# Attention scores computed on the 32 rows of their head, straight from stacked q and k

**Profiler page.** The page is one execution under the profiler, slowest core; times in us unless marked ns, Lnnn a source line. Parts: engine busy times, 40 slices in busy tenths (PEclk is TensorE's granted clock), DMA queues, the critical chain, the costliest instruction groups (busy, mean ns, idle before and its releaser), DMA issues.

```text
span 674.1 us, 12777 instructions
## 1 busy us (share of the span) xinstructions
PE 528.2 (78%) x3440; PEld 364.6 (54%) x3441; DVE 451.7 (67%) x979; ACT 359.5 (53%) x675; POOL 307.1 (46%) x658
## 2 busy tenths in 40 slices
PE   0601699999943899999999999998631599999960
PEld 0501588888842454445444544442331488888860
DVE  4699366666632888888888888881338466566645
ACT  1350355555521137888888888889410255555530
POOL 4373588888842112222222233111320478888840
PEclk9999999999985559999999999999855599999995
DMA  8660011111113343544455444410121011111106
GB/s 270 209 196 1 24 44 47 44 46 44 47 37 87 80 89 83 130 116 102 111 114 116 99 105 118 113 37 24 49 81 44 24 37 48 42 44 47 43 32 187
DMA packets 110375, 54.07 MB, mean 80 GB/s; under 512 B 72896, under 2 KB 96832, under 8 KB 110336
## 3 DMA queue, kind: packets, MB, share of 16 engines
q1 hardware_dynamic: 105216, 43.10, 25.3%
q0 software_dynamic: 5120, 10.50, 5.3%
HBM read 30.89 MB, written 22.68 MB: 79 GB/s over the span
## 4 chain that ended last, share of the span: by engine, by line
PE 52%; DVE 21%; issue 8%; POOL 8%; DMA 6%; ACT 3%; SPq 1%; POOLq 0%; DVEq 0%; ACTq 0%
PE S L1223 10%; PE PVB L1251 8%; PE MISC L1203 8%; DVE mx L1057 6%; PE ST L1236 4%; PE ST L1195 4%; POOL big L544 3%; PE S L1187 2%; PE S L1189 2%; PE ST L1189 2%; PE S L1188 2%; PE ST L1187 2%; PE ST L1188 2%; POOL y_tok L554 2%; DMA big<-x_tok,row_now 2%
## 5 line engine op out<-in xcount | busy, mean ns | idle before, releaser
L1057 DVE TENSOR_REDUCE mx<-S 128x1 f32<-128x512 f32 x256 | 170.9, 683 | 34.4 <-PE S L1223 32.6
L731 ACT ACTIVATE big<-ST 128x1024 f32<-128x1024 f32 x128 | 130.4, 1021 | 26.0 <-PE ST L1236 24.2
L1223 PE MATMUL S<-stack,qz 128*128 128x512 f32 x256 | 123.7, 491 | 8.1 <-DVE mx L1057 3.0
L1203 PE MATMUL MISC<-w_exp,stack 128*128 x640 | 95.8, 292 | 2.7 <-DVE big L1006 2.7
L997 DVE TENSOR_TENSOR big<-ST,big 128x512 f32<-128x512 f32 x80 | 55.3, 692 | 61.3 <-ACT big L703 46.1
L1223 PEld LDWEIGHTS S<-stack,qz 128*128 128x128 f32 x256 | 51.9, 204 | 78.5 <-DVE mx L1057 47.5
L544 POOL DMA_INDIRECT big<-x_tok,row_now x80 | 80.3, 1004 | 13.6 <-issue 13.6
L554 POOL DMA_INDIRECT y_tok<-big,row_now x80 | 79.9, 999 | 12.6 <-issue 9.7
L1203 PEld LDWEIGHTS MISC<-w_exp,stack 128*128 128x128 f32 x640 | 81.2, 189 | 3.5 <-issue 3.5
L1236 PE MATMUL ST<-stack,kz 128*128 128x512 f32 x256 | 82.5, 405 | 0.6 <-ACT big L731 0.2
L1000 DVE TENSOR_TENSOR stack<-ST,stack 128x512 fp32r<-128x512 f32 x80 | 55.4, 692 | 25.2 <-ACT stack L707 25.2
(11 more groups left out here) (164 smaller groups left out, 869.6 us busy)
## 6 DMA issues: line engine op xcount, KB each, us to landing
stack<-qk_hop SPq DMA_DIRECT2D x16, 512.0 KB, 4.0
qk_hop<-qk_hl SPq DMA_DIRECT2D x96, 64.0 KB, 2.0
big<-in_w_gate_up SPq DMA_DIRECT2D x8, 512.0 KB, 5.0
x_tok<-xn_v SPq DMA_DIRECT2D x4, 1024.0 KB, 6.8
att_hop<-o_sb SPq DMA_DIRECT2D x16, 256.0 KB, 4.2
qz<-qk_hop SPq DMA_DIRECT2D x64, 48.0 KB
big<-in_w_down SPq DMA_DIRECT2D x8, 256.0 KB, 5.4
yg<-y_tok SPq DMA_DIRECT2D x16, 128.0 KB, 2.2
```

The costliest lines, as they stand in the source:

```text
L731: act.activation(prob[:, cp, b, :, :].rearrange("p c s -> p (c s)"), ST[k % 2][:, :], ACT.Exp, scale=HD ** -0.5).then_inc(a_exp, 1)
L1057: dve.tensor_reduce(mx[:, c % 2, u:u + 1], SB[u % 2][:, :], X, ALU.max).then_inc(a_max, 1)
L1203: ins = pe.matmul(y_p, src[:, r, P * k:P * (k + 1)], flat[:, ds(w_down + (2048 + 256 * k), 2 * D)], start=(k == 0 and part == 0), stop=(k ...
L1223: pe.matmul(SB[u % 2][:, :], qz[:, b, P * ch:P * (ch + 1)], k_st(r), start=True, stop=True).then_inc(a_s, 1)
```

**Timings so far.**

| what | value |
|---|---|
| time, median of 3 runs | 675.0 us (674.2 to 675.18) |
| profiled execution: span | 674.1 us (its own time is recorded only as this span, first to last instruction) |
| TensorE matmul busy | 528.2 us (78%) |
| VectorE busy | 451.7 us (67%) |
| ScalarE busy | 359.5 us (53%) |
| GpSimd busy | 307.1 us (46%) |
| mean granted TensorE clock | 0.911 of full speed |
| row maxima, 256 of them | 170.9 us of VectorE |
| exponentials, 128 | 130.4 us of ScalarE |
| scores for the maxima, 256 | 123.7 us of TensorE, mean 491 ns |
| scores, 256 | 82.5 us of TensorE, mean 405 ns |
| copies of k, 64 | 40.0 us of ScalarE, mean 625 ns |
| DMA fills of q, 64 | 48 KB each |

**Task.**

```python
def _L0_attn_ref(x, Wqkv, bqkv, Wo, bo):
    ...
    qkv = x @ Wqkv.T + bqkv
    qkv = qkv.reshape(B, H, S, 3 * hd)
    q, k, v = jnp.split(qkv, 3, axis=-1)
    scores = jnp.einsum('bhsd,bhtd->bhst', q, k) * (1.0 / math.sqrt(hd))
    attn = jax.nn.softmax(scores, axis=-1)
    vals = jnp.einsum('bhst,bhtd->bhsd', attn, v)
    vals = vals.reshape(B, S, D)
    return vals @ Wo.T + bo
...
x = x + 0.5 * _L0_ffn_ref(_layernorm(x, axis=-1), L0_ffn_W_gate, L0_ffn_We_gate, L0_ffn_We_in, L0_ffn_We_out)
x = x + _L0_attn_ref(_layernorm(x, axis=-1), L0_attn_Wqkv, L0_attn_bqkv, L0_attn_Wo, L0_attn_bo)
x = x + 0.5 * _L0_ffn_ref(_layernorm(x, axis=-1), L0_ffn_W_gate, L0_ffn_We_gate, L0_ffn_We_in, L0_ffn_We_out)
```

**Patch.** Both copies and their semaphores go. The matmuls take as both operands the 24 or 25 rows of their head in `stack`, so that they use 32 of the array's rows, at row 32b. The zeros that a DMA writes once to `x_tok` come from `stack`. The two waits of `max_write` change places.

```diff
--- before.py
+++ after.py
@@ -93,8 +93,6 @@
         big = sb("big", [P, 8192])
         stack = sb("stack", [P, 4096], f32r)
         xn_v = sb("xn_v", [P, TILES * D])
-        qz = sb("qz", [P, NB, S], f32r)
-        kz = sb("kz", [P, NB, S], f32r)
         xT_split = sb("xT_split", [P, 512], f32r)
         w_small = sb("w_small", [P, 4 * D + E])
         w_qk = sb("w_qk", [P, 2, 2, D], f32r)
@@ -212,7 +210,7 @@
 
         x_loaded, small_loaded, w_raw = sem("x_loaded"), sem("small_loaded"), [sem(f"w_raw{i}") for i in range(4)]
         init_ready, zeroed, hop_init = sem("init_ready"), sem("zeroed"), sem("hop_init")
-        a_qz, a_kz, v_ones = [sem(f"a_qz{b}") for b in range(NB)], sem("a_kz"), sem("v_ones")
+        v_ones = sem("v_ones")
         const_ready, pool_step = sem("const_ready"), sem("pool_step")
         w_hi_done, w_lo_dve, w_lo_pool = sem("w_hi_done"), sem("w_lo_dve"), sem("w_lo_pool")
         LO_DVE, LO_POOL = (0, 1, 7), (2, 3, 4, 5, 6)
@@ -317,7 +315,7 @@
             sp.wait_ge(init_ready, 2)
 
             sp.dma_start(x_tok[0:PADS, :].rearrange("(n p) d -> p n d", p=P),
-                         kz[:, 0:2, :].rearrange("p a (b d) -> p (a b) d", d=D).bitcast(f32)).then_inc(zeroed, 16)
+                         stack[:, 3072:4096].rearrange("p (a d) -> p a d", d=D).bitcast(f32)).then_inc(zeroed, 16)
             publish(sp, 0)
             for e in range(4, E):
                 expert_weights(e)
@@ -377,20 +375,12 @@
                 sp.dma_start(stack[:, 1024 * r:1024 * (r + 1)].rearrange("p (k s) -> p k s", k=2).bitcast(f32),
                              qk_hop[c % 2].rearrange("k p s -> p k s")).then_inc(a_stacked[r], 16)
 
-            def fill_qz(it, c, b):
-
-                n = tile_no(it, c)
-
-                wait(sp, a_s, n * 16 + NC * b - 12)
-                sp.dma_start(qz[32 * b:32 * b + KROWS, b, :].bitcast(f32), qk_hop[c % 2, 0, 32 * b:32 * b + KROWS, :])\
-                    .then_inc(a_qz[b], 16)
-
             def max_write(it, c):
 
 
+                sp.wait_ge(a_negm, tile_no(it, c) + 1)
                 if it is not None or c > 0:
                     sp.wait_ge(a_mrow[(c - 1) % 4], quarter_no(it, c - 1) * 64 + 64)
-                sp.wait_ge(a_negm, tile_no(it, c) + 1)
                 sp.dma_start(max_hop, neg_m[:, :].bitcast(f32)).then_inc(a_mhop, 16)
 
             def max_read(it, c):
@@ -420,8 +410,6 @@
 
             def turn(it, c):
                 ok = lambda n: it is not None or 0 <= n < TILES
-                if ok(c + 2):
-                    fill_qz(it, c + 2, 3)
                 if ok(c + 5):
                     results(it, c + 5)
                 if ok(c + 3):
@@ -434,13 +422,8 @@
                     qk_read(it, c + 3)
                 if ok(c - 1):
                     out_write(it, c - 1)
-                if ok(c + 3):
-                    fill_qz(it, c + 3, 0)
-                    fill_qz(it, c + 3, 1)
                 if ok(c - 1):
                     out_read(it, c - 1)
-                if ok(c + 3):
-                    fill_qz(it, c + 3, 2)
 
             results(None, 0)
             for_turns(sp, turn)
@@ -491,8 +474,7 @@
                 if f == 0:
                     pool.memset(stack[:, 0:S].bitcast(f32), 0.0)
                     pool.memset(stack[:, S:2 * S].bitcast(f32), 1.0).then_inc(init_ready, 1)
-                    pool.memset(qz[:, :, :].bitcast(f32), 0.0)
-                    pool.memset(kz[:, :, :].bitcast(f32), 0.0).then_inc(init_ready, 1)
+                    pool.memset(stack[:, 3072:4096].bitcast(f32), 0.0).then_inc(init_ready, 1)
                     for e in LO_POOL:
                         low_part(pool, e).then_inc(w_lo_pool, 1)
                 slots_pool(pool, f)
@@ -731,15 +713,6 @@
                 act.activation(prob[:, cp, b, :, :].rearrange("p c s -> p (c s)"), ST[k % 2][:, :], ACT.Exp,
                                scale=HD ** -0.5).then_inc(a_exp, 1)
 
-            def fill_kz(it, c, b):
-
-                n, r = tile_no(it, c), c % 4
-                act.wait_ge(a_stacked[r], quarter_no(it, c) * 16 + 16)
-
-                wait(act, a_st, n * 8 + b - 3)
-                rows = slice(32 * b, 32 * b + KROWS + 1)
-                act.activation(kz[rows, b, :], k_st(r)[rows, :].bitcast(f32), ACT.Copy).then_inc(a_kz, 1)
-
             def negm(it, c):
 
                 n = tile_no(it, c)
@@ -805,10 +778,6 @@
                         qk_evac(it, c + 4)
                     if ok(c):
                         exps(it, c, k)
-                    if k < 2 and ok(c):
-                        fill_kz(it, c, k + 2)
-                    if 4 <= k < 6 and ok(c + 1):
-                        fill_kz(it, c + 1, k - 4)
                     if k == 1 and ok(c - 2):
                         vals_hi(it, c - 2)
                     if k == 2 and ok(c - 1):
@@ -1206,21 +1175,20 @@
             slot_turns(pe, turn)
 
         def attention_pe(pe):
-            def cols(t, b, c=None):
-                t = t[:, b, :]
+            def head(t, b, rows, c=None):
+
+                t = t[BLK * b:BLK * b + rows, :]
                 return t if c is None else t[:, P * c:P * (c + 1)]
 
             def scores_for_max(it, c, u):
 
                 n, r = tile_no(it, c), c % 4
                 b, ch = u // NC, u % NC
-                if ch == 0:
-                    if b == 0:
-                        pe.wait_ge(a_stacked[r], quarter_no(it, c) * 16 + 16)
-                    pe.wait_ge(a_qz[b], n * 16 + 16)
+                if u == 0:
+                    pe.wait_ge(a_stacked[r], quarter_no(it, c) * 16 + 16)
 
                 wait(pe, a_max, n * 16 + u - 1)
-                pe.matmul(SB[u % 2][:, :], qz[:, b, P * ch:P * (ch + 1)], k_st(r), start=True, stop=True).then_inc(a_s, 1)
+                pe.matmul(SB[u % 2][:, :], head(q_st(r), b, KROWS, ch), head(k_st(r), b, KROWS), start=True, stop=True).then_inc(a_s, 1)
 
             def scores(it, c, k):
 
@@ -1228,13 +1196,11 @@
                 cp, b = k // NB, k % NB
                 if k == 0:
                     pe.wait_ge(a_mrow[r], quarter_no(it, c) * 64 + 64)
-                if cp == 0:
-                    pe.wait_ge(a_kz, n * NB + b + 1)
                 wait(pe, a_exp, n * 8 + k - 1)
                 for cc in range(2):
                     ch = 2 * cp + cc
-                    ins = pe.matmul(ST[k % 2][:, 512 * cc:512 * (cc + 1)], kz[:, b, P * ch:P * (ch + 1)], q_st(r),
-                                    start=True, stop=True)
+                    ins = pe.matmul(ST[k % 2][:, 512 * cc:512 * (cc + 1)], head(k_st(r), b, KROWS + 1, ch),
+                                    head(q_st(r), b, KROWS + 1), start=True, stop=True)
                 ins.then_inc(a_st, 1)
 
             def values(it, c, cp, cc):
```

**Effect.** The edit cost 18.4% of the run time.

The kernel after took 797.83 us (median of four runs, 796.97 to 798.68) against 674.69 us before: a ratio of 1.1835, 95% interval 1.1814 to 1.1855. The change costs 123 us; 678 us, in a range of 664 to 702, had been predicted.

What follows compares the result with a forecast made beforehand. TensorE and VectorE were taken to alternate as attention's limit. Tiling changes (0.8 us) against overlap (0.6) gave +0.2 us per tile, times 16 about +3 us: 678 us, range 664 to 702, with 0.52 for slower by over 0.2%.

Steps and rivals of the forecast that it cites:

- Two rivals: Attention, from the follow-ups: overlap shortens busy time and loses the clock, 680 to 720 us; tiling changes lose it, over 740.
- No gain from freeing ScalarE and the DMAs: Attention: removing k copies, 2.5 us of ScalarE per tile, and q's DMA fills counts nothing, as ScalarE is off the chain.
- About four more changes of tiling of 0.2 us where TensorE is the limit, 0.8 us per tile: Attention: transposes of maxima and x and q/k projections now change the array's tiling too, adding 0.8 us per tile.
- Neighbours of different heads overlap, worth 0.6 us per tile: Attention, beside the value matmuls: score matmuls of different heads overlap, at most 0.96 us per tile, counted as 0.6.
- The sum I had made for tiling less overlap: Attention: 0.8 us for tiling changes against 0.6 for overlap, +0.2 us per tile, times 16 about +3 us.
- A score on 32 rows takes the same time as one over all rows, 0.23 to 0.24 us: Attention's score matmuls: 32 rows cost the same 0.23 to 0.24 us as full rows, since the same 512 columns stream.
- a worse way: Attention: should matmuls on fewer rows not hold TensorE's clock, the time passes 700 us; no separate chance given.

**Why the prediction was wrong.**

**The main cause is TensorE's clock.** With score matmuls on 24 or 25 rows of the array the granted clock stayed at 0.50 (1.2 of 2.4 GHz) through attention. With matmuls over all 128 rows it had also begun attention at 0.50, but had risen to 1.00 near 250 us. The period of a tile rose from 14.92 to 23.57 us, and the kernel from 674.7 to 797.8 us. With the 32-row matmuls alone, and every copy of q and k still made, the kernel took 800.2 us at the same 0.50; with no copies and all 128 rows it took 669.5 us and the clock rose to 1.00. The value matmuls, which the diff doesn't touch, went from a mean of 604 to 1059 ns.

**In these runs the clock went with the rows in use and their tiling, not with busy time.** TensorE was busy for 38.93 of 40 us at 0.50 after the change, and for 39.53 at 1.00 before it. With every score on rows 0 to 71, which adds no changes of tiling and no overlap, the kernel took 689.3 us in one run: the clock rose some 40 us later than on 128 rows and then held. With the 64 rows of a pair of heads it took 751.8 us in one run, and the clock went up and down. Two rivals fell. With every head on the same 32 rows, so that no neighbours could overlap, the clock was still at 0.50, and the kernel took 841.7 us. With 128 rows and five more changes of tiling per tile, by small 32-row matmuls, the clock rose to 1.00, and the kernel took 683.4 us. Fewer rows alone are so shown to delay the clock; that they alone keep it at 0.50 is not shown, because every run that stayed there was also tiled by rows. How much that tiling adds of itself stays open: from 72 rows untiled to 64 rows tiled the time went up by 62 us, more than eight rows would suggest beside the 20 us between 128 and 72. Not tried is whether 32 rows would hold a clock that was already up; with 64 rows it fell again.

Zeros in the stationary operand did not cost the clock: the kernel before had them on the rows of the three other heads, and reached the full clock, while the same copies read on 32 rows alone (800.2 us) did not. The padding that looked like waste came with the full clock. The moving operand had the data of all four heads throughout, so what zeros there would do was not seen.

The steps of the prediction, one by one:

- *No gain from freeing ScalarE and the DMAs.* Right for the loop: without the copies and on 128 rows the period was 14.93 us against 14.92. But on 128 rows the kernel without the copies took 5 us less in all (ratio 0.992), and I had counted nothing for that. At least part was saved ahead of attention's loop: the load of expert outputs that opens attention started at 195.0 us in place of 198.2.
- *About four more changes of tiling of 0.2 us where TensorE is the limit, 0.8 us per tile.* Right in sum, with some luck in its factors: small 32-row matmuls that added five such changes per tile lengthened the period by 0.78 us, their own time included, so that one change was worth at most 0.16 us there. The Trainium skill, TensorEngine Tiling (Array Packing), section Tiling Modes, says that a change of mode drains the engine. The trace agrees: a projection matmul took 0.26 us after one, against 0.11 for its neighbour.
- *Neighbours of different heads overlap, worth 0.6 us per tile.* Right in kind: their starts coincide in the timeline. At the half clock, where TensorE limits nearly every step, the overlap was worth 3.11 us per tile. Its size at the full clock on 32 rows was not seen; on 64 rows, in a stretch of full clock, a tile took 15.56 us, 0.64 above before. The sum I had made for tiling less overlap was +0.2; for 32 rows at the full clock no run shows it.
- *A score on 32 rows takes the same time as one over all rows, 0.23 to 0.24 us.* This is the step that failed. It holds at an equal clock: at 0.50, early in attention, the first score took 0.80 us in the chain on 24 rows and 0.81 on 128. But it took for granted that the clock would rise as before. On 24 or 25 rows it did not, and a score cost 0.43 us in place of 0.23. I had named the clock in one sentence as a worse way, and had left it out of the sum and, at a top of 702 us, nearly out of the range. The warning was in a row that I had quoted and did not price: from 225 to 265 us the clock averaged 0.69 although TensorE was 95% busy, so a high busy share did not assure the full clock. The question was what else in the work did, and the diff took three quarters of the rows away.

Put together per tile, from the periods of four kernels: 14.92 before; +0.78 for the changes of tiling (15.70, at the full clock, no overlap); +10.98 for the clock (26.68, the 32-row form without overlap); -3.11 for the overlap (23.57, the kernel after). The clock's term is fourteen times the next one against the change (10.98 / 0.78). It takes the changes of tiling in the two forms to be worth the same, five in the one and five or six in the other, and puts all else that fewer rows bring under the clock; no run isolates either.

The Trainium skill, TensorE: Matmul & The Clock Gate, section Part 1: The HAM clock gate, says that the gate follows how busy TensorE has recently been. By that rule the change would have kept its clock, since the busy share hardly moved (38.93 against 39.53 of 40 us). The measurement decides against that reading, if busy is taken as the profile's busy share: here nearly the same share stood at either level, and a share of 40.00 of 40 us, on 32 rows without overlap, at 0.50.

**What to carry to other kernels.**

Before cutting a matmul to fewer rows of the array, ask whether the rest of the stretch holds the clock without it: a matmul over 32 rows streams the same columns and saved no time by itself here (0.80 us against 0.81 at the same clock), and it left everything around it at half the clock, a net loss of 123 us where dropping the copies alone had gained 5. In a profile, look at the granted clock of the stretch and at matmuls that the diff doesn't touch; if these are slower too, the loss comes through the clock and not through the changed instructions' own cost. Overlap of row tiles is real and pays where TensorE waits for nothing else, but it has to be more than the two-neighbour overlap of this order of work to make up for a lost clock.

**What the runs showed of the hardware that was not expected.**

- At nearly equal busy share the granted clock differed with the rows that the score matmuls used, from 305 to 345 us or as said: 1.00 on 128 rows; on 72 rows 0.50, then 0.77 and 1.00 in successive stretches of 40 us from 225 us; up and down between 0.50 and 1.00 on 64 rows; 0.50 on 24 or 25 rows. The last two forms are tiled by rows, the first two are not.
- Zeros in the stationary operand did not lower the clock: with the zero-padded copies over 128 rows it was 1.00, with the data of all four heads in the moving operand.
- A score matmul on one set of 32 rows starts at the same instant as one on another set (both at 362.37 us), and the two scores behind the first then add 0.43 us to the chain, against 0.85 with every head on the same rows, at the same clock of 0.50.
- At the full clock one change of tiling adds 0.15 to 0.20 us in the chain to the matmul behind it: 0.26 against 0.11 us for a projection, 0.43 against 0.23 to 0.24 for a score.
